# A vision tower block on eight cores: the convolution sums of group 1 kept in SBUF instead of in PSUM banks

### What does this kernel compute?

```python
h = patches @ W.T + b + pos                      # 128 images x 196 tokens x 192
xn = _layernorm(h) * ln_w + ln_b                 # a second norm inside, affine
def _causal_conv1d(x, w, b):                     # K = 4 taps, 512 channels
    xp = jnp.pad(x, ((0, 0), (K - 1, 0), (0, 0)))
    y = b
    for k in range(K):
        y = y + xp[:, k:k + L, :] * w[:, k]
    return y
def _mamba2(xn, ...):
    zxbcdt = xn @ in_proj_w
    xBC = _silu(_causal_conv1d(xBC, conv_w, conv_b))
    ...                                          # xh, Bm, Cm are slices of xBC
    y = _selective_scan(xh, dt, A, Bm, Cm) + xh * D
    y = rmsnorm(y * _silu(z)) * rms_w
    return y @ out_proj_w
h = h + (x + (y * sigmoid(gate)) @ out_w + out_b)
# then: one shared and three routed experts (top 2), silu(x @ g) * (x @ u) @ d
```

### What does the change do?

The constant `PSUM_CONVS` goes from 2 to 1. Group 0's sums stay in the idle banks; group 1's now go to the SBUF buffer `conv`, the one that groups 2 to 7 use already. The constant also appears in the waits of the first experts of group 0: they now wait for the silu of group 0, not for that of group 1.

```diff
-PSUM_CONVS = 2
+PSUM_CONVS = 1
```

### What did one profiled run look like?

The page is one execution under the profiler, slowest core; times in us unless marked ns, Lnnn a source line. Parts: engine busy times, 40 slices in busy tenths (PEclk is TensorE's granted clock), DMA queues, the critical chain, the costliest instruction groups (busy, mean ns, idle before and its releaser), DMA issues.

```text
span 494.9 us, 11753 instructions; the slowest of 8 cores (490.3 to 494.9 us)
## 1 busy us (share of the span) xinstructions
PE 458.7 (93%) x4184; PEld 328.1 (66%) x4184; DVE 391.3 (79%) x1000; ACT 378.7 (77%) x828; POOL 266.3 (54%) x266
## 2 busy tenths in 40 slices
PE   3875687899999999999999999999999998998996
PEld 2843464666777777876687678676877775666564
DVE  4578677978888997799959995999789978865543
ACT  3479677599679987999799969996899769736531
POOL 4369565326745467437545756466654642853332
PEclk9868768899999999999999999999999999999999
DMA  7955620020015000500042002300110003000100
GB/s 207 315 145 137 163 81 15 16 87 1 1 38 184 1 2 3 216 5 2 1 131 91 3 1 100 121 3 2 63 62 3 0 15 111 2 2 2 56 2 29
DMA packets 11179, 29.96 MB, mean 61 GB/s; under 512 B 1664, under 2 KB 3008, under 8 KB 11120
## 3 DMA queue, kind: packets, MB, share of 16 engines
q1 hardware_dynamic: 11120, 29.20, 18.8%
HBM read 24.25 MB, written 2.48 MB: 54 GB/s over the span
## 4 chain that ended last, share of the span: by engine, by line
PE 78%; DMA 6%; ACT 5%; DVE 4%; issue 3%; POOL 2%; SPq 1%; POOLq 0%; DVEq 0%; ACTq 0%
PE down L1720 5%; PE down L1722 4%; PE down L1721 4%; PE mix L1583 4%; PE gate L1670 4%; PE mix L1433 4%; PE mix L1560 4%; PE gate L1673 3%; PE gate L1671 3%; PE gate L1672 3%; PE up L1671 3%; PE up L1672 3%; PE up L1673 3%; PE up L1670 3%; PE gate L1678 2%
## 5 line engine op out<-in xcount | busy, mean ns | idle before, releaser
L634 POOL TENSOR_TENSOR fh_lo<-fh,fh_hi 128x384 f16<-128x384 f32 (+1 forms) x96 | 95.0, 991 | 120.2 <-ACT fh_hi L860 119.6
L1720 PE MATMUL down<-down_hi,fh_hi 128*128 128x192 f16 (+1 forms) x288 | 71.0, 247 | 0.2 <-DVE acc L1315 0.2
L1722 PE MATMUL down<-down_hi,fh_lo 128*128 128x192 f16 (+1 forms) x288 | 70.8, 246 | 0.0
L1721 PE MATMUL down<-down_lo,fh_hi 128*128 128x192 f16 (+1 forms) x288 | 70.8, 246 | 0.0
L860 ACT ACTIVATE fh_hi<-fh 128x384 f16<-128x384 f32 (+1 forms) x96 | 50.3, 524 | 7.1 <-DVE fh L1297 2.5
L1107 DVE SCALAR_TENSOR_TENSOR conv<-xpad,cols,conv 128x392 f32<-128x392 f32 x72 | 48.4, 673 | 2.8 <-ACT conv L715 1.1
L853 ACT ACTIVATE ft<-gate 128x384 f32<-128x384 f32 (+1 forms) x56 | 27.7, 494 | 27.4 <-PE gate L1678 19.2
L1315 DVE SCALAR_TENSOR_TENSOR acc<-down,comb,acc 128x192 f32<-128x192 f32 (+1 forms) x73 | 28.0, 412 | 22.9 <-PE down L1722 18.8
L826 ACT ACTIVATE decay<-cum_all,ncum 98x196 f32<-98x196 f32 x96 | 43.3, 451 | 0.0
L1143 DVE SCALAR_TENSOR_TENSOR wgt<-decay,gm 98x588 f32<-98x588 f32 x48 | 37.7, 796 | 4.0 <-ACT decay L827 3.8
L1300 DVE TENSOR_TENSOR fh<-ft,up 128x384 f32<-128x384 f32 (+1 forms) x56 | 31.2, 556 | 10.4 <-ACT ft L853 7.3
(11 more groups left out here) (316 smaller groups left out, 1566.1 us busy)
## 6 DMA issues: line engine op xcount, KB each, us to landing
patches<-in_patches SPq DMA_DIRECT2D x14, 576.0 KB, 5.0
cum_all<-cum_scratch SPq DMA_DIRECT2D x24, 300.1 KB
acc<-h SPq DMA_DIRECT2D x7, 288.0 KB, 3.1
out<-acc SPq DMA_DIRECT2D x7, 288.0 KB, 4.4
patches<-in_patches SPq DMA_DIRECT2D x6, 192.0 KB, 7.3
cum_all<-in_w SPq DMA_DIRECT2D x2, 547.0 KB, 9.7
ft<-in_experts_gate SPq DMA_DIRECT2D x2, 384.0 KB, 3.9
fh<-in_experts_up SPq DMA_DIRECT2D x2, 384.0 KB, 6.4
```

The lines of the kernel that those rows point to most:

```text
L634: gp.tensor_tensor(fh_lo[:, e % 2, k, c], fh[:, (t - 1) % 2, c], fh_hi[:, e % 2, k, c], ALU.subtract).then_inc(flo_ready.sem, 1)
L1720: M(out, hi, down_hi[:, w], start=(k == 0), stop=False, skip_group_check=True)
L1721: M(out, hi, down_lo[:, w], start=False, stop=False, skip_group_check=True)
L1722: ins = M(out, lo, down_hi[:, w], start=False, stop=(k == NF - 1), skip_group_check=True)
```

### What were the times without the change?

| what | before |
|---|---|
| median of 3 runs | 495.88 us (495.72 to 495.9) |
| the profiled execution, time | 496.58 us |
| the profiled execution, span of its slowest core (core 2) | 494.9 us |
| spans of the eight cores | 490.3 to 494.9 us |
| PE busy | 458.7 us, 93% |
| DVE busy | 391.3 us, 79% |
| ACT busy | 378.7 us, 77% |
| POOL busy | 266.3 us, 54% |

### What happened to the run time?

Change in run time: +0.44%.

The changed kernel takes 498.39 us, median of four executions (497.96 to 499.25), against 495.89 us for the kernel before (495.72 to 496.7): 1.0044 times as long, with a 95% interval of 1.003 to 1.0059. It is slower by 2.5 us. One execution of each was traced: 496.58 us before and 499.25 us after, with slowest cores of 494.9 and 497.5 us. Some executions are disturbed by a low clock on one die, in a later measurement of the changed kernel three of four; times, medians and counts here leave them out, so that of that measurement only the traced execution (499.22 us) is used.

The account below looks back on a forecast made before the run. Kernel bound by TensorE after the prologue, but by waits between TensorE, VectorE and ScalarE at 72 to 100 us. Of 0.9 us added work, about 0.3 us counts: 496.2 us, range 495.3 to 497.3.

Parts of the forecast that it names:

- The waits of the first experts on group 1's sums are worth nothing: At the first experts' gate matmul, 98.72 us: it follows straight on a TensorE matmul, so removing the wait gains nothing.
- The adds cost 12 x 0.04 = 0.5 us more on VectorE: Group 1's twelve VectorE adds: SBUF page mean 673 ns against 631 in PSUM, together 0.5 us more.
- The chain holds perhaps a third of 0.9 us: Between 72 and 100 us: of 0.9 us added VectorE and ScalarE work, about 0.3 us lengthens the kernel.
- ScalarE's 0.4 us of added work: Group 1's first taps (0.13 us for four) and silus (0.14 us for three, about as much for four small) slow down.
- The clock shifts by some tenths either way: Between 72 and 100 us: small shifts move TensorE's clock falls and recoveries, some tenths of a microsecond either way.
- The strongest way to the other side: Group 1: four adds meeting GpSimd take 1406 ns, 3.1 us more, half in the chain: 497.6 us; slower by over 0.2%: 0.22.

### Why was the prediction wrong?

Forecast were 496.2 us, a range of 495.3 to 497.3 and no change that counts; measured were 498.39 us, slower by 0.44%.

**The waits of the first experts on group 1's sums are worth nothing.** Right. With the sums in SBUF and these waits left as they were, TensorE waits at the same places for the same time as in the changed kernel (0.8 us for VectorE's product `gated`, 1.0 us at line 1532, which reads tile 3), and the kernel takes 1.0035 times as long as the one before.

**The adds cost 12 x 0.04 = 0.5 us more on VectorE.** This term was mis-sized, and it is where the forecast failed first. The mean over all adds in SBUF says little about two tiles at one place. Ten of the twelve adds of group 1 cost nothing; the other two met an operation of GpSimd and took about 1172 and 1261 ns instead of 631, 1.17 us together. (In four of 24 traced cores whose clock was low just then a third add was long too, and two of the three took about 1260 and 1410 ns.) They stand in tiles 0 and 1, ahead of `gated`, for which TensorE waits. `gated` itself is 0.76 us late: the kernel before lost some 0.4 us at this place already, on a small VectorE operation that met GpSimd there and took 0.59 us instead of 0.17.

**The chain holds perhaps a third of 0.9 us.** It holds most of it: TensorE's wait for `gated` went from 0.3 to 0.8 us, the waits at line 1583 (for GpSimd's `y_lo`, which the same collision stretches) and at line 1532 grew by 0.2 us each, and from the first add of group 1 to the core's end a core takes 417.3 instead of 416.5 us where the clock doesn't fall in between, 0.8 us more. With tiles 0 and 1 put back into PSUM 0.25 us of it is left; with tiles 2 and 3 put back, 0.55 us. ScalarE's 0.4 us of added work was right in size, and about half of it reached TensorE, at line 1532.

**The clock shifts by some tenths either way.** Wrong in size, and the larger part of the miss in most cores. With all four sums in SBUF the granted clock fell to 1.2 GHz about 27 us after the first add, in 17 of 24 traced cores; in the kernel before it fell there in 0 of 16. Ahead of it TensorE had just idled for 1.0 us at line 1532 instead of 0.8, and 0.8 instead of 0.3 earlier; behind it the experts of group 0 keep TensorE full. Those cores take 418.3 to 419.0 us from the first add to the end, 1.0 to 1.7 us more than the two cores of 417.3 us in which the clock didn't fall at all. The kernel before has falls of its own, 1 and 18 us after the first add in 6 of 16 traced cores, worth 1.0 us (417.5 against 416.5 us). The other five cores with the sums in SBUF fall early like these, and none of them again at 27 us; where no later fall follows they take 417.9 to 418.1 us, only about half a microsecond more than before.

**The strongest way to the other side**, 497.6 us by four adds that take 1406 ns because GpSimd works beside them, named the right mechanism and was given too little weight. Its price is near the result by luck: it took four long adds of 1406 ns where there are two of 1172 and 1261, it left out the fall of the clock, and its own terms (half of 3.1 us on 495.88) give 497.4.

**The main cause of the slower time is the place of group 1's sums, above all in tiles 0 and 1**: there two adds with both tensors in SBUF meet GpSimd, `gated` is 0.76 us late, TensorE idles as much longer, and with 0.2 us of idle time from the slower silus of tile 3 that costs 0.8 us by itself. In most cores a fall of the clock follows; that the added idle time sets it is likely but not shown. That lateness of VectorE alone can do the first part was shown with all sums left in PSUM: small VectorE operations put into these tiles made `gated` 1.24 us late, and a core without a fall took 1.4 us more. The loss that the experiments support is 1.3 to 1.9 us for the average core: from the first add to the end the changed kernel takes 418.2 and 418.6 us on average in its two traces, against 416.9 before, and with the sums in SBUF and the waits as before the mean span is 495.67 against 493.74 us (9 and 30 executions). The measured 2.5 us is that of the slowest core against a kernel before that was early on that occasion: its median there was 495.9 us, and in three later measurements 497.5 to 498.2. What is above 1.9 us isn't explained by the change. The cores of the kernel before reach group 1's adds anywhere from 73.7 to 77.6 us after their start.

The Trainium skill bears on the long adds. Its page "SBUF — State Buffer", section "Who interferes with whom", says that a VectorE instruction with two SBUF inputs contends with a GpSimd instruction that reads SBUF, and one with at most one SBUF input, outside VectorE's two-port modes, doesn't. The traces agree: 631 ns at most beside GpSimd with the sum in PSUM, 1172 and 1261 with it in SBUF. The page's section "Summary: rules for kernel authors" adds that of such a pair the one that issues second blocks fully until the first is done. The traces show this order twice in a row, with less than the full block: each GpSimd operation began while an add had 0.41 us to run and grew by 0.27 us; the next add began while GpSimd had 0.75 or 0.84 us to run and grew by 0.54 or 0.63 us.

### What carries over to other kernels?

Before an operand is moved between PSUM and SBUF, look in the timeline at what GpSimd does at that very moment: the price is paid by the one operation that meets it, not by the mean of the line. Ask also what that operation shields: here a small one behind it had paid a part of the price before. Then ask what waits for VectorE next: a few tenths of a microsecond more of idle TensorE were followed, in most cores, by a fall of the clock that cost more than the idle time did. And where one execution is compared with another, split the spans at the first changed instruction: what differs ahead of it is not the change.

### What did the runs show of the hardware beyond that?

A ScalarE write into PSUM is faster than one into SBUF: 682 against 712 ns for a first tap, and reads too, about 480 against 530 ns for a silu of 128 x 392 and 330 against 366 ns for one of 64 x 196.

The fall of the clock at 27 us goes by small differences. Among the traced cores without the early fall it came in 19 of 23 where TensorE had just waited 1.0 us at line 1532 (17 of 19 with 0.8 us for `gated` before it, 2 of 4 with 0.3), in 0 of 16 where it had waited 0.8 us there (0 of 10 with 0.3 for `gated`, 0 of 6 with 0.8), and in 2 of 6 with 0.9 us there and 1.6 for `gated`, where VectorE was made late. So it goes with the wait just ahead of it more than with the longer one 20 us earlier, and the slower silus of tile 3, worth a quarter of a microsecond by themselves, may decide whether the fall comes. No run lengthened or shortened that wait alone. Some cores fall once more between 408 and 414 us, in kernels with and without the change (four of eight with tiles 2 and 3 in PSUM, two of eight in the second trace of the changed kernel, one of 16 before), for 0.9 to 1.4 us; what sets that one wasn't tried.
